# A four-layer decoder on eight Trainium2 cores: the local layer as one pipeline over token tiles, and small-head attentions that take their scores twice

## The chip, the cores and the metric

The kernel runs on the eight cores of one Trainium2 chip. Four cores share one of the two batch elements. Each of the four computes the layers spoken of here for all 512 tokens by itself; the cores don't talk to each other. Time is microseconds on the device, of the slowest core. Engines: PE (TensorE), DVE (VectorE), ACT (ScalarE), POOL (GpSimd), and SP, which only issues transfers here.

## The reference

Twelve sublayers (four times self attention, cross attention, feed-forward) over x of 512 tokens by 128 features. Four of them are touched:

- `L1_attn`: self attention, 16 heads of 8 features, 512 queries by 512 keys, no mask: `softmax(q k^T / sqrt(8)) v`, no output product.
- `L1_xattn` and `L2_xattn`: cross attention of the 512 tokens over 154 context tokens, 16 heads of 8, the first with a causal mask. Biases on every product, and an output product.
- `L1_ffn` (the local layer): six depths, and at each depth

```
x = x + attn(shift(x)) ; x = x + ffn(layernorm(shift(x)))
attn: q,k,v = shift(x) @ Wqkv (128 -> 3*1024), 16 heads of 64
      q,k = l2norm * gain, rotated with a scale that depends on the position
      windows of 32 queries see their own 32 keys and the 32 before (masked band), times 8
      softmax, times v, all heads joined @ Wo (1024 -> 128)
ffn:  a, gate = xn @ W1 (128 -> 2*341); (a * gelu(gate)) @ W2
```

`shift` moves the upper half of the features by one token. So a tile of 128 tokens needs of the other tiles only the token and the 32 keys and values just before it.

## The kernel before

x lies as `xT`: features on partitions, 512 tokens as four tiles of 128 (`TILES`). Work is written as stages (`Core.stage`): in a stage each engine has a list of instructions in program order, tied by semaphores, and no engine enters the next stage before all have left this one. Within a stage the order of each engine's list is written out by hand; there is no planner.

**Local layer** (`l1_ffn`, from L2114). Each of six depths runs four stages one after the other, each over all four tiles:

- `local_projections` (L1753). Per tile, queries and keys (L1793: two products of 512 columns each), values per window of 64 tokens (L1802: eight products per tile, so that the values lie ready on the partitions that the windows need, every token in two windows). ACT squares (L1854), copies values (L1864); DVE multiplies by the cosine and sine tables (L1918 to L1923), sums squares per head (L1924) and inverts lengths (L1907, L1909); POOL adds the two parts (L1953) and scales by the inverse length (L1784, L1948); PE turns queries and keys to feature-major (L1808), and ACT copies them out (L1776, L1869). Keys go into a buffer with a zero half per head, so one product takes two heads at once.
- `local_attention` (L1961). Eight units (4 tiles by 2 groups of 8 heads): the band mask as a bf16 product (L1989), scores (L1994: 16 products per unit, 32 query columns as weights, 128 moving columns, four of them side by side in four column strips), maximum (L2076), subtract (L2080), exp (L2055), row sums (L2086), turn (L2004), copy (L2060), times values (L2013), divide (L2095), turn again (L2022), copy (L2064), output product (L2032). At its end x and the shifted copy are renewed (L2097, L1717, L1715).
- `normalise` (L378) and the feed-forward stage (L2165 to L2198): 512 columns at a time.

**Small-head attentions.** `narrow_attention` (L1446) goes over (heads, token tile) steps: scores with the queries on the partitions (L1516), maximum by DVE (L1589), exp by ACT (L1563), turn by PE (L1525), copy of the turned probabilities shared by ACT and DVE (L1490), times values (L1531). In `l1_attn` queries and keys are split in three bf16 parts and stacked by head through device memory (`stack_heads`, L1376) before the first score. In the cross attentions the keys are copied 16 times, each masked to one head (L1682, L1690).

## Time and profile before

| | |
|---|---|
| runs without the profiler | 1588.81, 1589.09, 1589.53 us; median 1589.09 |
| profiled execution | 1590.98 us, span of its slowest core 1589.2 us |
| spans of the cores | 1571.2 to 1589.2 us |
| busy, slowest core | PE 79%, PE weight load 50%, DVE 55%, ACT 49%, POOL 16% |
| local layer | 514 to 1143 us of the span |
| `L1_attn` inner part / `L1_xattn` / `L2_xattn` | 336 to 434 / 451 to 500 / 1335 to 1382 us |

The span is from the first to the last instruction of a core. Busy time of PE counts overlapping matmuls by their modelled ends, so a PE that shows busy is not at its peak. A fp32 product shows as two matmul records, a fp32 transposition as one.

### The profile page before, as it was taken

The numbers are of one execution on the slowest core, as the hardware profiler recorded it, in microseconds if no ns is written. First come the engines' busy times: TensorE is split into PE (matmuls) and PEld (weight loads), VectorE is DVE, ScalarE is ACT, GpSimd is POOL, SyncE is SP. The second block draws the span as 40 slices with busy tenths as digits, with TensorE's granted clock in tenths as the row PEclk, the third lists the DMA queues.
The fourth block names the chain that finished last, engine by engine and source line by source line (L and its number), as shares of the span: only waits on it lengthen the run. The fifth ranks groups of instructions, "written<-read, shape, count | busy, mean of one in ns | idle before, by whom it ended". The sixth has DMA issues, their size and how long they took to land. (4 is left out here: it accounts for less than half of the span.)

```text
span 1589.2 us, 25220 instructions; the slowest of 8 cores (1571.2 to 1589.2 us)
## 1 busy us (share of the span) xinstructions
PE 1248.5 (79%) x8792; PEld 801.0 (50%) x8792; DVE 876.4 (55%) x1999; ACT 786.6 (49%) x1452; POOL 248.1 (16%) x140
## 2 busy tenths in 40 slices
PE   4796889947888888898888978888832787968864
PEld 1785656625465364373553734635510445536753
DVE  4432436637734964857739658487242893434342
ACT  3212332226755845846648467475431785624332
POOL 1310000000050701604207024051000000001010
PEclk8775779968978998999989999999855897968885
DMA  2000045010000020010200201000038411300000
GB/s 55 11 1 1 1 143 131 1 43 37 1 1 1 1 85 1 18 68 1 85 1 0 85 1 58 28 0 29 1 104 228 144 54 34 132 0 0 1 1 2
DMA packets 41982, 63.25 MB, mean 40 GB/s; under 512 B 7191, under 2 KB 33553, under 8 KB 40545
## 3 DMA queue, kind: packets, MB, share of 16 engines
q1 hardware_dynamic: 40625, 61.14, 12.8%
q8 instruction: 72, 1.18, 0.3%
q10 hardware_dynamic: 1232, 0.50, 0.2%
q14 instruction: 53, 0.43, 0.1%
HBM read 50.55 MB, written 11.08 MB: 39 GB/s over the span
## 5 line engine op out<-in xcount | busy, mean ns | idle before, releaser
L1953 POOL TENSOR_TENSOR cosed<-cosed,sined 128x1024 f32<-128x1024 f32 (+1 forms) x48 | 106.8, 2224 | 390.4 <-DVE sined L1923 390.4
L1525 PE MATMUL ps<-work,prob 128*128 128x128 f32 (+1 forms) x768 | 124.0, 288 | 17.5 <-ACT prob L1563 8.3
L1525 PEld LDWEIGHTS ps<-work,prob 128*128 128x128 f32 (+1 forms) x768 | 97.9, 151 | 59.2 <-ACT prob L1563 36.4
L1864 ACT COPY values<-ps 64x512 f32<-64x512 f32 x192 | 111.3, 580 | 6.9 <-PE ps L1802 5.0
L1793 PE MATMUL ps<-Wqkv,shifted 128*128 128x512 f32 x192 | 95.7, 628 | 17.2 <-PEq L145 12.4
L1589 DVE TENSOR_REDUCE top<-ps 128x1 f32<-128x512 f32 (+1 forms) x128 | 72.8, 581 | 63.8 <-PE ps L1516 63.8
L1802 PE MATMUL ps<-Wqkv,shifted 128*64 128x512 f32 x384 | 103.2, 638 | 3.8 <-ACT values L1864 3.8
L1563 ACT ACTIVATE prob<-ps,top 128x154 f32<-128x154 f32 (+1 forms) x192 | 83.8, 494 | 22.0 <-DVE top L1589 21.5
L1516 PE MATMUL ps<-keys,queries 72*128 72x512 bf16 x128 | 53.4, 427 | 44.1 <-DMA keys<-keys_parts 26.2
L1808 PE MATMUL ps<-work,cosed 128*128 128x128 f32 x384 | 58.9, 302 | 34.0 <-ACT keys L1776 15.9
L1490 ACT COPY turned<-ps 128x512 f32<-128x512 f32 (+1 forms) x128 | 73.8, 578 | 23.3 <-PE ps L1525 22.9
L1808 PEld LDWEIGHTS ps<-work,cosed 128*128 128x128 f32 x384 | 46.4, 154 | 75.4 <-POOL cosed L1784 31.4
L1436 POOL MEMSET values<- 77x1024 f32 (+1 forms) x3 | 3.7, 1235 | 482.8 <-PEq L145 482.8
L1793 PEld LDWEIGHTS ps<-Wqkv,shifted 128*128 128x128 f32 x192 | 34.4, 197 | 69.6 <-issue 54.3
L1918 DVE TENSOR_TENSOR cosed<-ps,table 128x1024 f32<-128x1024 f32 x48 | 56.4, 1176 | 14.1 <-ACT square L1854 14.1
L1854 ACT ACTIVATE square<-ps 128x1024 f32<-128x1024 f32 x48 | 49.2, 1024 | 29.2 <-PE ps L1793 28.5
L2095 DVE TENSOR_TENSOR out<-ps,sums 128x512 f32<-128x512 f32 x48 | 33.2, 692 | 45.9 <-PE ps L2013 45.1
L1280 ACT ACTIVATE gated<-ps 128x512 f32<-128x512 f32 x36 | 21.5, 597 | 74.4 <-PE ps L1237 74.4
L1924 DVE TENSOR_REDUCE lengths<-square 128x16 f32<-128x1024 f32 x48 | 58.0, 1209 | 0.0
L2055 ACT ACTIVATE prob<-prob 128x512 f32<-128x512 f32 x48 | 30.3, 631 | 55.1 <-DVE prob L2080 55.1
L445 DVE RECIPROCAL std<-std 128x2 f32<-128x2 f32 (+2 forms) x36 | 6.0, 165 | 92.0 <-ACT std L433 92.0
L1907 DVE TENSOR_SCALAR lengths<-lengths 128x16 f32<-128x16 f32 x48 | 54.5, 1136 | 0.0
(535 smaller groups left out, 2851.4 us busy)
## 6 DMA issues: line engine op xcount, KB each, us to landing
Wqkv<-in_L_ffn_Wqkv SPq DMA_DIRECT2D x6, 1536.0 KB, 9.6
relative<-rows SPq DMA_DIRECT2D x32, 288.0 KB, 5.2
window<-relative SPq DMA_DIRECT2D x16, 512.0 KB, 6.9
table<-in_c_xpos SPq DMA_DIRECT2D x6, 512.0 KB, 8.1
Wo<-in_L_ffn_Wo SPq DMA_DIRECT2D x6, 512.0 KB, 5.1
gate<-in_L_ffn_gate SPq DMA_DIRECT2D x9, 256.0 KB, 8.1
up<-in_L_ffn_up SPq DMA_DIRECT2D x9, 256.0 KB, 8.2
down<-in_L_ffn_down SPq DMA_DIRECT2D x9, 256.0 KB, 8.8
```

The lines of the kernel that those rows point to most:

```text
L1490: copy(turned[:, quad % 2, h % QUAD:h % QUAD + G, :, P * t:P * t + P], turned_at(i)).then_inc(done, 1)
L1525: mm = nc.tensor.transpose(turned_at(i)[:, g, k, :], prob[:, i % PR, g, a:a + m], core.const["ident"])
L1563: ins = nc.scalar.activation(prob[:, i % PR, g, :], src[:, g, :], ACT.Exp, bias=top[:, i % PR, g:g + 1])
L1589: nc.vector.reduce_max(best, score(i), AX, negate=True).then_inc(max_found, 1)
L1793: mm = nc.tensor.matmul(made(kind)[:, BLK * half:BLK * half + BLK], xs[:, WIN + P * t:WIN + P * t + P], Wqkv[:, INNER * kind + BLK * half: ...
L1802: mm = nc.tensor.matmul(value(b)[LOOK * odd:LOOK * odd + LOOK].rearrange("p (c d) -> p c d", c=WC), xs[:, WIN * b:WIN * b + LOOK], W_value ...
L1808: mm = nc.tensor.transpose(back[:, P * c:P * c + P], cosed[:, s % 4, P * c:P * c + P], core.const["ident"])
L1864: ins = nc.scalar.copy(v[half, b, :, odd, :], value(b)[half].rearrange("p (c d) -> p c d", c=WC))
L1907: nc.vector.tensor_scalar(one, one, 1e-12, None, ALU.max).then_inc(floored, 1)
L1918: nc.vector.tensor_tensor(by_head(cosed[:, s % 4, :]), a, tab(0, 0, D64), ALU.mult)
L1924: nc.vector.reduce_sum(lengths[:, kind, t, :], by_head(square[:, kind, :]), AX).then_inc(summed, 1)
L1953: nc.gpsimd.tensor_tensor(cosed[:, s % 4, 0:width], cosed[:, s % 4, 0:width], sined[:, 0:width], ALU.add).then_inc(added, 1)
```

## The change

Three parts, and small constants with them.

**1. The local layer becomes one stage.** The 6 depths by 4 tiles are 24 tiles in a row. Step s works on four of them at once: `a = s` (products, squares, rotation), `b = s-1` (turn heads, scores, maximum, exp), `c = s-2` (turn probabilities, times values, output product), `e = s-3` (layer norm and feed-forward). There are 27 steps, and steps 3 to 23 carry all four. Each engine's list is a loop over steps; the order inside a step is fixed:

```
tensor: project(a, 0), turn_heads(b, 0), turn_heads(b, 1), centre(e), turn_heads(b, 2), turn_heads(b, 3),
        variance(e), project(a, 1), spread_std(e), turn_probs(c, 0), turn_probs(c, 1), widen(e),
        apply(c), project_values(a), scores(b), narrow(e), project_out(c)
scalar: make_square(a, 0), copy_heads(b, 0), copy_heads(b, 1), square_centre(e), table Sqrt,
        copy_heads(b, 2), copy_heads(b, 3), root_std(e), table Gelu, make_square(a, 1), shift_norm(e),
        copy_probs(c, 0), copy_probs(c, 1), take_gelu(e), table Sqrt, root_lengths(a), copy_y(c),
        copy_values(a), table Exp, take_exp(b)
vector: sum_probs(c), take_rotations(a, 0), scale_probs(c), invert_std(e), gain_norm(e), sum_squares(a, 0),
        take_rotations(a, 1), sum_squares(a, 1), gate(e), invert_lengths(a), take_max(b), add_ffn(e),
        subtract_max(b), add_attention(c)
gpsimd: add(a, 0), add(a, 1), scale(a, 0), shift(e), scale(a, 1)
```

This is the list of calls of one step, of which each stands under `if live(...)` for its tile. The calls that differ in shape from before:

```
+            def scores(u):
...
+                for odd in range(2):
+                    nc.tensor.matmul(core.bank(2 + odd), ident, band[...], start=True, stop=True)
+                for c in range(WC):
+                    for j in range(PER_TILE):
+                        for odd in range(2):
+                            mm = nc.tensor.matmul(core.bank(2 + odd)[WIN * j:WIN * j + WIN, LOOK * c:LOOK * c + LOOK],
+                                                  q[half, c, WIN * j:WIN * j + WIN], k[half, c, WIN * b:WIN * b + LOOK], ...)
...
+            def apply(u):
...
+                for i in range(4):
+                    for j in range(PER_TILE):
+                        for low in range(2):
+                            for odd in range(2):
+                                mm = nc.tensor.matmul(core.bank(6 + odd)[D64 * low:D64 * low + D64, ...],
+                                                      by_window[half, u % 2, j, D64 * m:D64 * m + D64], turned[half, m, WIN * j:WIN * j + WIN], ...)
...
+            def project(s, kind):
...
+                if depth(s) and kind == 0:
+                    pe.wait_ge(x_shifted, 2 * (s - TILES + 1))
+                if kind:
+                    pe.wait_ge(rotated, 2 * s + 1)
+                elif s:
+                    pe.wait_ge(values_copied, s)
```

Keys lie by head on 64 partitions, without zero halves; a tile's 1024 scores per query fill two banks. In `apply` the values are the weights (64 by 64) and 32 turned probabilities move. Exp is taken in PSUM in place, and the probabilities are divided before they are turned, so the second turn of the outputs goes. Values are one product of all 128 tokens (two matmuls of 512 columns); ACT copies them, SP stores the tile (512 KB) to device memory and loads it back by window, every token twice (two loads of 512 KB):

```
+                sp.dma_start(scratch.ap()[WIN + P * tile(s):WIN + P * tile(s) + P, :], values[:, s % 2]).then_inc(values_stored, 16)
+                sp.wait_ge(values_stored, 16 * (s + 1))
+                if s >= 2:
+                    sp.wait_ge(y_done, s - 1)
+                for odd in range(2):
+                    dst, src = of_windows(s, odd)
+                    sp.dma_start(dst, src).then_inc(windows_loaded, 16)
```

The weights of the next depth are loaded into second buffers at a depth's first tile (Wqkv, gains) and last tile (Wo, W1, W2, vec). The rotation table stays on the chip; POOL multiplies it by the gains once per depth.

**2. `narrow_attention` gives way to `strip_attention`** for `L1_attn` and both cross attentions. Heads lie in 32-row strips (four heads of 8 features each); queries are masked to one head of each strip. A unit is (head group, key or token tile, strip). Scores are made with the queries on the partitions only to find the maximum; 8 rows of spare features then carry the negated maximum, and the scores are made a second time with the keys on the partitions, less the maximum already, so exp gives the turned probabilities at once:

```
+            def scores(u):
...
+                    mm = nc.tensor.matmul(score(u)[:, w, :], qm[strip(r), g, P * t:P * t + P], kT[strip(r), 0:nk], ...)
...
+            def turned_scores(m):
...
+                r = (r + 2) % 4
...
+                mm = nc.tensor.matmul(turned(m), km[strip(r), g, first:first + rows], qx[strip(r), g, :], start=True, stop=True)
...
+            for u in range(n + U + LAG):
+                if u < n:
+                    scores(u)
+                if U <= u < n + U and u % U == 2:
+                    turn_max(u // U - 1)
+                m = u - U - LAG
+                if m >= 0:
+                    turned_scores(m)
+                    if m % 4 == 3 and m >= 7:
+                        sum_values(m // 4 - 1)
```

With n = 64 and U = 16 in `L1_attn` and n = 32 and U = 8 in the cross attentions. Each of the two score products has 32 rows of weights, in fp32; the two kinds use three PSUM banks each. DVE takes one maximum per unit and ACT one exp per unit, of 128x512 or 77x512. The stage before it (`strip_operands`) has four masked copies on ACT, four on DVE, and two memsets on POOL of 128x2048.

**3. What goes with it.** The three-part bf16 split and the trip of heads through device memory in `L1_attn` go; the 16 masked key copies in the cross attentions go (L1682, L1690); POOL's clearing of `keys` and `values` during `L1_xattn` goes. Host-side layouts of Wqkv, Wo and gains change to fit.

## Rows read from the trace of the kernel before

**Rows 1.** Page, part 1: busy time of each engine in the whole span.
```profile
PE 1248.5 (79%) x8792; PEld 801.0 (50%) x8792; DVE 876.4 (55%) x1999; ACT 786.6 (49%) x1452; POOL 248.1 (16%) x140
```

**Rows 2.** Windows: stretch, length; busy per engine (instructions); granted clock, DMA share, GB/s.
```profile
514.00:1143.00 629.00, 544.21 (x5076) 312.83 (x5076) 425.69 (x630) 389.65 (x624) 184.54 (x90) 0.94 0.09 29
621.00:671.00 50.00, 40.73 (x161) 16.55 (x161) 42.95 (x54) 39.33 (x61) 30.75 (x15) 0.97 0.00 1
671.00:705.00 34.00, 33.81 (x642) 26.92 (x642) 22.27 (x40) 15.26 (x26) 0.00 (x0) 1.00 0.29 100
705.00:727.00 22.00, 16.87 (x51) 8.94 (x51) 7.01 (x13) 10.50 (x21) 0.00 (x0) 0.84 0.00 1
336.00:434.00 98.00, 68.41 (x448) 40.67 (x448) 63.49 (x116) 62.06 (x103) 1.80 (x1) 0.83 0.09 33
451.00:500.00 49.00, 44.59 (x272) 29.97 (x272) 23.18 (x56) 37.23 (x102) 22.79 (x7) 0.93 0.01 2
```

**Rows 3.** Timeline: the first scores of `L1_attn`.
```profile
354.15 1.87 PE L1516 MATMUL ps<-keys,queries 72*128 72x512 bf16 x4 [18.65 <-DMA keys<-keys_parts]
```

**Rows 4.** Groups, 336 to 434 us (`L1_attn`).
```profile
L1589 DVE TENSOR_REDUCE top<-ps 128x1 f32<-128x512 f32 x64 | 42.3, 685 | 22.9 <-PE ps L1516 22.9
L1563 ACT ACTIVATE prob<-ps,top 128x512 f32<-128x512 f32 x64 | 42.0, 688 | 18.4 <-DVE top L1589 17.9
```

**Rows 5.** Timeline of a projection tile: start, length, engine, line, instruction (idle before, releaser).
```profile
630.85 1.98 PE L1793 MATMUL ps<-Wqkv,shifted 128*128 128x512 f32 x4 [0.78 <-DVE sined L1923]
...
632.87 1.02 ACT L1854 ACTIVATE square<-ps 128x1024 f32<-128x1024 f32 x1 [0.70 <-PE ps L1793]
...
633.46 1.16 DVE L1918 TENSOR_TENSOR cosed<-ps,table 128x1024 f32<-128x1024 f32 x1
...
634.53 0.68 DVE L1922 TENSOR_TENSOR sined<-ps,table 128x512 f32<-128x512 f32 x1
635.13 0.68 DVE L1923 TENSOR_TENSOR sined<-ps,table 128x512 f32<-128x512 f32 x1
...
635.73 1.21 DVE L1924 TENSOR_REDUCE lengths<-square 128x16 f32<-128x1024 f32 x1
635.89 2.36 POOL L1953 TENSOR_TENSOR cosed<-cosed,sined 128x1024 f32<-128x1024 f32 x1 [0.37 <-DVE sined L1923]
...
636.85 1.43 DVE L1907 TENSOR_SCALAR lengths<-lengths 128x16 f32<-128x16 f32 x1
...
638.72 1.90 POOL L1948 TENSOR_TENSOR cosed<-cosed,lengths 128x1024 f32<-128x1024 f32 x1 [0.47 <-DVE lengths L1909]
```

**Rows 6.** Timeline of the local attention and what follows it.
```profile
672.18 0.39 PE L1989 MATMUL ps<-band,ident 128*128 128x512 bf16 x1
...
672.50 1.08 PE L1994 MATMUL ps<-keys,q 128*32 128x128 f32 x32
...
675.64 0.57 ACT L2060 COPY turned<-ps 128x512 f32<-128x512 f32 x1
...
703.89 2.00 PE L2032 MATMUL ps<-q,Wo 128*128 128x128 f32 x16
...
704.70 1.28 ACT L210 ACT_TABLE_LOAD   x1
...
705.99 0.20 ACT L210 ACTIVATE spare<-work 128x1 f32<-128x1 f32 x1
```

**Rows 7.** Groups, 514 to 1143 us: busy, mean ns of one, idle before them.
```profile
L1994 PE MATMUL ps<-keys,q 128*32 128x128 f32 x1536 | 52.2, 276 | 0.2 <-issue 0.2
...
L1994 PEld LDWEIGHTS ps<-keys,q 128*32 128x32 f32 x1536 | 39.0, 109 | 13.6 <-issue 13.6
...
L1802 PEld LDWEIGHTS ps<-Wqkv,shifted 128*64 128x64 f32 x384 | 21.7, 140 | 59.6 <-issue 33.5 <-ACT values L1864 26.2
```

**Rows 8.** Page, part 6: transfers, KB each, median us from issue to landing.
```profile
Wqkv<-in_L_ffn_Wqkv SPq DMA_DIRECT2D x6, 1536.0 KB, 9.6
...
window<-relative SPq DMA_DIRECT2D x16, 512.0 KB, 6.9
```

More of the change, by code:

```diff
@@ L1696, in narrow_cross, with l1_xattn @@
         normalise(core, core.xT, [(core.const["centre"], core.xT), (W["Wo"], qT)], XBLOCKS, bias=centring.out)
-def l1_xattn(core, mem):
-    k, v = core.local = core.buffer(mem, [P, H16, WIN + S], "keys"), core.buffer(mem, [P, BLOCKS, WC, 2, D64], "values")
-    narrow_cross(core, "L1_xattn_", True, [v[LOOK:P, :, :, 0, :], v[0:LOOK, :, :, 1, :], k[D64:P, 0::2], k[0:D64, 1::2],
-                                           k[0:D64, 0::2, 0:WIN], k[D64:P, 1::2, 0:WIN]])
+def l1_xattn(core):
+    narrow_cross(core, "L1_xattn_", True)
 def l2_xattn(core):
     narrow_cross(core, "L2_xattn_", False)
-def shift_tokens(copy, xs, x, shifted, halves):
-    for half in halves:
-        if half:
-            copy(xs[D64:P, WIN + 1:WIN + S], x[D64:P, 0:S - 1]).then_inc(shifted, 1)
-        else:
-            copy(xs[0:D64, WIN:WIN + S], x[0:D64, :]).then_inc(shifted, 1)
 def rotate(core, units):
@@ L2102, in l1_ffn_weights @@
 def l1_ffn_weights(core, mem):
     io = core.io
-    Wqkv, table, gains = (core.buffer(mem, s, n) for s, n in (([P, 3 * INNER], "Wqkv"), ([P, 2, 4, 2, D64], "table"), ([P, 2, 2, D64], "gains")))
-    def loads(depths, d):
-        return [(table, io["c_xpos"]), (Wqkv, io["L1_ffn_Wqkv"][depths][d]),
-                (gains, io["L1_ffn_gains"][depths][d].unsqueeze(0).broadcast_to([P, 2, 2, D64]))]
-    core.fetch("l1f", core.consts(mem, "band") + loads(slice(0, 1), 0))
-    return Wqkv, table, gains, loads
+    D = lambda n, d: io["L1_ffn_" + n][d]
@@ L2114, in l1_ffn @@
+    core.fetch("l1f", core.consts(mem, "band") + [(base, io["c_xpos"])] + for_tokens(0) + for_ffn(0))
+    return base, gains, Wqkv, Wo, W1, W2, vec, for_tokens, for_ffn
 def l1_ffn(core):
-    nc, io = core.nc, core.io
+    nc = core.nc
     x = core.xT
-    D = lambda n: io["L1_ffn_" + n]
+    STEPS = DEPTH * TILES
+    SCORES, VALUES, FFN = 1, 2, 3
+    PARTS = [(j, min(P, DI - P * j)) for j in range(3)]
     with ExitStack() as mem:
@@ new lines, in l1_ffn @@
+        tile, depth = lambda u: u % TILES, lambda u: u // TILES
+        live = lambda u: 0 <= u < STEPS
+        tokens = lambda u: slice(P * tile(u), P * tile(u) + P)
+        made_in = core.bank(0, 2)
+        by_head = lambda a: a.rearrange("p (h d) -> p h d", h=H16)
+        score = core.bank(2, 2)
+        four = lambda i: core.bank(i).rearrange("p (c q) -> p c q", c=4)
+        small = lambda i: core.bank(5)[:, P * i:P * i + P]
+        per_head = lambda a: a.unsqueeze(2).broadcast_to([P, H16, D64])
@@ L2778, in network @@
         core.own = sb([P, M], "own")
-        c = {n: sb(list(io["c_" + n].shape)) for n in ("ident", "mean", "centre", "cols", "headmask", "modulo32")}
+        c = {n: sb(list(io["c_" + n].shape)) for n in ("ident", "mean", "centre", "cols", "strips", "modulo32")}
         core.const.update(c)
-        core.spare = sb([P, 64], "spare")
+        core.spare = sb([P, 160], "spare")
         def consts(m, *names):
@@ L2809, in network @@
                 core.reserve(tag, where, make)
-            if layer is l1_xattn:
-                layer(core, local)
-            else:
-                layer(core)
+            layer(core)
             if layer in until:
```

982 lines of the change are left out of this document (572 added, 410 removed).

## The prediction

> **What bounds the kernel now.** I read the page first. No engine is full over the span; PE shows 79% and everything else about half [rows 1], so the time is set stage by stage, and the second view is the windows of the stages that the change touches [rows 2]. The local layer takes 629 us of 1589, six depths of 105 us, or 26.2 us per tile and depth. Its three kinds of stage have different limits. Projections (50 us per depth): DVE 43, PE 41, ACT 39, POOL 31 us busy. Attention (34 us): PE alone is full, DVE 22, ACT 15. Norm and feed-forward (22 us): DVE 7, ACT 10.5, PE 17, at a granted clock of 0.84, a chain in which everyone waits for someone. Over the layer DVE is busy 426 of 629 us and ACT 390: two thirds. What one stage leaves idle another could use, if they ran together; that is what the change does. In `L1_attn` (98 us) DVE and ACT are busy 63 and 62 us, in `L1_xattn` (49 us) 23 and 37, and `L2_xattn` is like it (47 us). In `L1_attn` neither is full; PE waits 18.65 us for the first score's operands [rows 3], and later ACT waits 17.9 us in all for DVE [rows 2, 4]. Third I read the timelines for single durations [rows 5, 6].
>
> **Local layer: work of one full step.** A step does all the work of one tile. Durations:
>
> PE. One projection kind is four records of 512 columns, 1.98 us in all, of which the next product overlaps the tail of 0.28 (L1793) [rows 5, 7]: 1.72. Three kinds (queries, keys, and values, which were eight products with 64 columns of weights per tile): 5.2 us. Sixteen records of 128 columns take 2.00, one per 0.11 (L2032) [rows 6]. 24 transpositions at 0.11: 2.6. Feed-forward and norm on 128 columns: 24 records at 0.11: 2.6. Output product, 16 records: 1.7. Band: two of 0.21: 0.4. That is 12.5.
>
> Scores and `apply` have no equal in the trace. Each is 64 products, 128 records. Four column strips side by side are there: 32 records of 128 columns in 1.08 us, of which 0.28 is the length of one [rows 7], so four records per 0.11 us (L1994) [rows 6]. In scores a record moves 64 columns: 0.053 us of array time. With four side by side that is 32 groups by 0.055, 1.75 us; with eight (the two halves of the rows too) 0.9. `apply` moves 32 columns but loads 64 columns of weights; a load of 64 takes 0.031 us longer than one of 32 [rows 7], so about 0.06 us per load. Four quarters side by side: 32 groups by 0.06, 1.9 us; if only two go side by side 3.8. Lower and upper ends for the two together: 2.8 and, at the pace of one record per 0.026 us which the trace never beats over a long run (0.81 us for 31) [rows 6], 6.7. I take 1.75 and 2.4, near the row with four strips. Changes of shape between strips and whole array show as some 0.1 us between records of different kinds (the band starts at 672.18, the first score at 672.50, where 0.21 would do [rows 6]); six per step, 0.6. PE in all: 17.3 us.
>
> The Trainium skill, page "TensorEngine Tiling (Array Packing)", Key Properties, says that a change of tiling mode drains the engine. The 0.1 us above agrees with a short drain; were it a whole record's 0.28 at each change, the step would be 1 us longer.
>
> ACT. Two squares 2.04, four head copies 2.3, two probability and two output copies 2.3, values 1.02, exp over 1024 about 1.05 (as the square), norm and gelu pieces some 2.4, and four table loads with their dummy, 1.48 each: 5.9 [rows 5, 6]. Sum 17.0. Before, 390/24 = 16.2: the loads per tile eat what the fewer copies save.
>
> DVE. Two rotations 2.35 each (1.07, 0.60 and 0.68 by their starts), four passes over 1024 by reductions at 1.12 to 1.21, two products over 1024 at 1.1 each, small ones 2.0, and the floor of the lengths, 1.43 where POOL is at work (L1907) [rows 5]: 15.0; before 426/24 = 17.7. POOL: 2 x 2.36 + 2 x 1.90 and two small copies: 9.5 of room for 21.
>
> **The loop that sets a step.** No engine fills it, so I walked one step, t from the start of the first projection. Projection to 1.95; square 2.0 to 3.0; rotation 3.05 to 5.4; second projection 5.5 to 7.4 (PE turns heads in between). ACT meanwhile: two copies (4.2), two norm pieces (4.7), table (6.2), two copies (7.4), root (7.6), table (9.1), and only then the second square, to 10.1, which had been ready since 7.4. Second rotation to 12.5. On PE: probabilities turned by 9.2, feed-forward in from 10.5 (it waits for `shift_norm` behind that square) to 12.0, `apply` to 14.4, values to 16.2, band and scores to 18.5, last result at 18.8. DVE: maximum to 20.1, `add_ffn` 20.4. POOL: two dependent copies that renew the shifted x of this tile for the next depth, no row shows their size; I take 1.2 (0.6 to 2.0), 21.6. There the next step's projection starts, which waits for them, as tile s needs tile s-4 of the depth before. The other way round (subtract 21.5, exp 22.6, sum of probabilities 23.9, next rotation) gives 20.9, so the first decides: **21.6 us per step**, against 26.2 now.
>
> 21 full steps: 454. The six partial ones, walked the same way: step 0 has only products, squares and rotations (second rotation to 11.0, values to 12.7, their copy to 13.8): 14; step 1 adds scores and maximum: 15; step 2 `apply`: 18; step 24 lacks the products: 16; then 12 and 12 for output product, norm and feed-forward with their tables: 87. Local layer 541 against 629: **88 us saved**. With the lower ends (scores and `apply` 1.4 less, POOL 0.6 less) 19.6 per step: 130 saved; with the upper ones (2.6 and 0.8 more) 25.0: 17 saved.
>
> Values through device memory: the copy is done at 17 of step s, and `apply` of that tile starts at 12.0 of step s+2: 38 us of room. A store of 512 KB and two loads of 512 KB at 6.9 us each take about 21 one after another, and at a depth's first tile Wqkv stands ahead of them in SP's queue, 9.6 us more [rows 8]. Hidden, with 7 us left; without that cover the step would be as long as half the trip.
>
> **Small attentions.** `L1_attn`: the head goes from 18 us [rows 3] to about 4.3: four masked copies of 128x512 on ACT and on DVE side by side, each at 0.57 to 0.69 as the copies and passes of rows 4 and 6 (2.8 at most), and POOL's two memsets beside them, bounded by one pass of 1024 elements for POOL, 1.90 [rows 5], each: 3.8, and half a microsecond for the stage. Then 84 loop rounds. In the first 20 only DVE works, one maximum per 0.65 us (0.69 long [rows 4]; passes of 512 start 0.60 apart where one follows another (L1922, L1923) [rows 5]): 13. In the other 64 ACT takes an exp per 0.65 us [rows 4], and every fourth round PE adds four products with values, which take all rows for 0.85 us: 0.85 a round in all, 54. End 2.5. Sum 74 against 98: 24 saved. This needs the score products of different 32-row strips to run side by side: one takes 0.85 us by itself, and two are due per round. The trace has no row of it; bounds: all four side by side 0.43 per round, hidden; one after another 1.7. I take side by side, as column strips do [rows 6]. Cross attentions: head 3.5 as now, 12 rounds of a maximum over 308 at 0.55, 32 rounds at 0.8, 4 for a PE at half clock in the beginning and for the end: 40 and 39 against 49 and 47: 17 saved. Together 41 (range 60 to a loss).
>
> **Sum.** 1591 (profiled execution; 1589.2 span and 1.8 around it) - 88 - 41 = 1462; the median lies 1.9 below the profiled one: **1460 us**.
>
> **Rivals.**
>
> - Pace of short matmuls. If a record cannot start more often than every 0.026 us in the mean, scores and `apply` are 3.3 each: 2.5 us more per step; over 22.5 steps (the partial ones hold one and a half more such pairs) 56 us: 1516. For it: the row with the densest records has just this pace. Against it: four times 128 columns side by side explain that pace as well, and with fewer columns it would be shorter. The page "TensorE: Matmul & The Clock Gate" of the Trainium skill (Part 1) states just such a floor, some 25 ns from start to start however few the columns; by it the time is this rival's.
> - The loop is longer by in-order waits that the walk misses (ACT's tables ahead of a square, DVE's floor locked by POOL, PSUM-to-PSUM passes of DVE slower): 26 us per step, 99 more: 1559. For it: the second square already waits 1.7 us in the walk.
> - Row strips take turns on the array. Then `L1_attn` is 128 passes of 0.85 and 16 of values, 132 us in place of 74; the cross attentions are 18 and 19 longer; `apply` goes two at a time (load and pass 0.08 a record, halved: 5.1 us) and scores 2.6: 3.5 per step, 79. Sum 1460 + 58 + 37 + 79 = **1634, slower**. It decides from a loss of 129 on, at which the strips overlap by less than about a quarter.
> - Windows come late: at a trip of 52 us in place of 31 the step is 26, 1559. Against: 9% DMA share in the layer now [rows 2].
> - No change: only by losses that happen to add up to 129.
>
> **Numbers.** Forecast 0.61, pace 0.14, longer loop 0.11, late windows 0.03, strips in turn 0.09, no change 0.02. A measurement of this kernel tells about 0.2% (3 us) from nothing. Faster 0.89, same 0.02, slower 0.09. Range 1400 (19.6 per step and 60 us off the attentions would be 1398) to 1560 (takes in pace and loop).
>
> **What would show it.** Two projections of the same kind one step apart are 21.6 us apart in full steps; at 24 or more with records of scores 26 ns apart, the pace rival. The wait ahead of the first projection of a step is for POOL. The second square starts just after a Gelu table load. `apply` never waits for a DMA. Score products in `L1_attn` start less than 0.5 us apart; at 0.85 the strips take turns. Exp in `L1_attn` runs at 0.8 to 0.9 us a unit. The forecast is wrong if the local layer is not between 495 and 610 us.

## The result, and the profile after

The changed kernel takes **1583.33 us** (median of 6 runs, 1579.54 to 1585.43) beside 1588.95 for the kernel before on the same chip: ratio 0.9963, 95% interval 0.9947 to 0.998. The change is clear of noise but small, 0.4%. The forecast was 1460, with a range from 1400 to 1560. The profiled execution took 1585.43 us, its span is 1583.6. Some executions of every kernel are slower on one die by some per cent; ratios here and below compare the others.

The page of the changed kernel, parts 1 and 2:

```profile
PE 1257.3 (79%) x11796; PEld 811.8 (51%) x11796; DVE 802.9 (51%) x1900; ACT 727.0 (46%) x1346; POOL 278.4 (18%) x198
...
PE   4796889969979986888888888888344878868864
...
PEclk8775779967965557899999999998755995568885
```

TensorE (PE) has as large a share of busy time as in [rows 1]. The last line tells more: the granted clock stands at 5 tenths, the lower of the two levels (1.2 of 2.4 GHz), in slices 13 to 15 and in 34 and 35, among others; those five hold the two cross attentions. The windows of the stages (columns as in [rows 2]):

```profile
336.00:436.00 100.00, 87.37 (x404) 32.35 (x404) 49.94 (x90) 40.82 (x72) 3.83 (x2) 0.81 0.00 1
449.00:581.00 132.00, 125.06 (x376) 50.10 (x376) 23.90 (x55) 25.32 (x42) 2.69 (x2) 0.51 0.00 0
593.00:1122.00 529.00, 441.68 (x8016) 319.14 (x8016) 370.03 (x576) 376.76 (x670) 230.70 (x148) 0.96 0.36 100
1308.00:1378.00 70.00, 61.82 (x272) 28.56 (x276) 21.29 (x49) 23.48 (x40) 2.69 (x2) 0.52 0.29 93
```

They are `L1_attn`, `L1_xattn`, the local layer and `L2_xattn`. Beside [rows 2] the local layer fell from 629 to 529 us. `L1_attn` takes 99 to 100 for 98; `L1_xattn` 132 for 49, with TensorE busy 125 of them at half clock; `L2_xattn` 70 for 47. Counted without gaps, from the last exp of one attention to the table load ahead of the next one's exps and so on, the differences are: up to the last exp of `L1_attn` +5 us, from there to `L1_xattn` -6, in it +79, from there to `L2_xattn`, with the local layer, -104, in it +22, behind it -2. Sum -6. **The pipeline saved a little more than was forecast, and the cross attentions gave it back.**

In `L1_xattn` the masked part repeats this (timeline of TensorE: start, length, line, instruction):

```profile
487.23 0.43 PE L1694 MATMUL ps<-ident,mask 128*77 128x128 bf16 x2
487.45 0.34 PE L1672 MATMUL ps<-mask,ident 128*128 128x154 bf16 x1
487.72 0.88 PE L1673 MATMUL ps<-kT,q_of_group 32*128 32x154 f32 x2
488.53 0.31 PE L1672 MATMUL ps<-mask,ident 128*128 128x154 bf16 x1
488.76 0.62 PE L1673 MATMUL ps<-kT,q_of_group 32*128 32x154 f32 x1
488.77 1.13 PE L1691 MATMUL ps<-q_less_max,k_of_group 32*77 32x512 f32 x1
...
489.70 1.05 PE L1691 MATMUL ps<-q_less_max,k_of_group 32*77 32x512 f32 x1
490.69 0.43 PE L1694 MATMUL ps<-ident,mask 128*77 128x128 bf16 x2
```

One round lasts 490.69 - 487.23 = 3.46 us, and TensorE waits for nobody. The rounds without the masks L1672, the other half, take 2.29. Between the products on 32 rows stand mask products on all 128 (L1672, L1694). Each of them starts when the strip products are through, and the next strip starts behind it. So most of the time one strip works where four have room.

### The profile page after: what moved, and what is told of

It reads as the page before. It is cut to its first block and busy times, and to the rows that moved or that the text cites. A ratio compares the mean times of both kernels' runs of the same rounds, so it can differ in the third digit from the quotient of the medians.

```text
span 1583.6 us, 30415 instructions; the slowest of 8 cores (1567.6 to 1583.6 us)
## 1 busy us (share of the span) xinstructions
PE 1257.3 (79%) x11796; PEld 811.8 (51%) x11796; DVE 802.9 (51%) x1900; ACT 727.0 (46%) x1346; POOL 278.4 (18%) x198
## 5 line engine op out<-in xcount | busy, mean ns | idle before, releaser
L1738 ACT ACTIVATE prob<-ps 128x512 f32<-128x512 f32 (+1 forms) x128 | 71.9, 595 | 196.1 <-PE ps L1694 99.8
L1691 PE MATMUL ps<-q_less_max,k_of_group 32*128 32x512 f32 (+1 forms) x256 | 141.4, 891 | 7.7 <-ACT prob L1738 4.5
L2373 POOL TENSOR_TENSOR rows<-rows,sined 128x1024 f32<-128x1024 f32 x48 | 113.0, 2354 | 185.5 <-DVE sined L2277 185.5
L1673 PE MATMUL ps<-kT,q_of_group 32*128 32x154 f32 (+1 forms) x384 | 128.3, 617 | 13.8 <-PEq L146 12.5
L1751 DVE TENSOR_REDUCE negated<-ps 128x1 f32<-128x512 f32 (+1 forms) x128 | 71.1, 582 | 122.7 <-PE ps L1673 122.5
L1999 PE MATMUL ps<-Wqkv,shifted 128*128 128x512 f32 x192 | 98.6, 638 | 23.5 <-DVE sined L2277 19.2
L1673 PEld LDWEIGHTS ps<-kT,q_of_group 32*128 32x128 f32 x384 | 72.2, 290 | 57.0 <-issue 29.3
L2368 POOL TENSOR_TENSOR rows<-rows,lengths 128x1024 f32<-128x1024 f32 x48 | 91.1, 1901 | 13.7 <-DVE lengths L2251 12.1
L2275 DVE TENSOR_TENSOR rows<-ps,table 128x1024 f32<-128x1024 f32 x48 | 58.8, 1224 | 34.6 <-ACT square L2160 34.6
L2103 PE MATMUL ps<-xn,W 128*128 128x128 f32 (+1 forms) x288 | 42.1, 301 | 25.6 <-ACT xn L2187 25.5
L2027 PE MATMUL ps<-work,rows 128*128 128x128 f32 x384 | 54.5, 276 | 3.3 <-ACT queries L2183 2.1
L2007 PE MATMUL ps<-Wqkv,shifted 128*128 128x512 f32 x96 | 50.7, 653 | 7.1 <-DVE sined L2277 7.1
L2027 PEld LDWEIGHTS ps<-work,rows 128*128 128x128 f32 x384 | 43.7, 141 | 20.9 <-issue 11.9
```

Source lines behind the costliest of these rows:

```text
L1673: mm = nc.tensor.matmul(score(u)[:, w, :], qm[strip(r), g, P * t:P * t + P], kT[strip(r), 0:nk], start=not masked, stop=True, skip_group_c ...
L1691: mm = nc.tensor.matmul(turned(m), km[strip(r), g, first:first + rows], qx[strip(r), g, :], start=True, stop=True)
L1738: nc.scalar.activation(prob[:, m // 4 % 3, r, :], turned(m), ACT.Exp).then_inc(probs_ready, 1)
L1751: nc.vector.reduce_max(nm[:, g, per_unit * a:per_unit * a + per_unit, at], score(u), AX, negate=True).then_inc(max_found, 1)
L1999: mm = nc.tensor.matmul(core.bank(half), xs[:, depth(s) % 2, WIN + P * tile(s):WIN + P * tile(s) + P], Wqkv[:, depth(s) % 2, first:first + ...
L2027: mm = nc.tensor.transpose(core.bank(bank)[:, P * c:P * c + P], rows[:, (2 * u + side) % 4, P * (4 * part + c):P * (4 * part + c) + P], co ...
```

## The experiments

**The local layer alone, and with strips in `L1_attn`.** The first takes the three attentions from the kernel before, the second only the two cross attentions:

```diff
-        strip_attention(core, S, SELF_KEYS, kT, strip_operands(core, mem, qT, kT, v, False), o)
+        (q, k), fetch_heads, arrived = stack_heads(core, mem, qT, kT)
...
+        narrow_attention(core, 1, S, SELF_KEYS, lambda h, t: (q[:, h, P * t:P * t + P], k[:, h, :]), values, o,
...
-    narrow_cross(core, "L1_xattn_", True)
+    wide_cross(core, "L1_xattn_", True)
-    narrow_cross(core, "L2_xattn_", False)
+    wide_cross(core, "L2_xattn_", False)
```

> The changed local layer alone; all three small-head attentions as before. Theory (strips cost what the pipeline saved): the local layer stays at 529 us, L1_attn at 98, L1_xattn at 49, L2_xattn at 47, and the time is 1589 - 97 = about 1492 us. Rival (the pipeline gives back part of its gain elsewhere, for instance in the stages after it or by a lower clock of the whole chip): more than 1510 us, with stages outside the four longer than in the kernel before.

> The changed local layer and strips in L1_attn; both cross attentions as before. Theory: L1_attn takes 99 us with strips and 98 without, so this is within 3 us of the kernel with the local layer alone, about 1493. Rival (strips in L1_attn slow the stages behind them by the clock that they leave): over 1500, L1_xattn over 52.

Measured: **1481.36 us** and 1482.75, ratios to the kernel before 0.9299 (0.9277 to 0.9321) and 0.9312 (0.929 to 0.9333). So the pipeline is worth 7% by itself, the first time is 11 us below the expected 1492, and strips in `L1_attn` change nothing that these runs can tell. No kernel of this document is faster than the first beyond noise. Windows of the first:

```profile
451.00:496.00 45.00, 41.34 (x251) 28.51 (x252) 23.21 (x56) 34.67 (x98) 0.95 (x1) 0.92 0.00 1
514.00:1043.00 529.00, 442.14 (x8021) 319.76 (x8022) 371.02 (x578) 379.25 (x675) 231.18 (x151) 0.95 0.38 100
```

The wide `L1_xattn` runs at a granted clock of 0.92. The local layer has the same busy times as in the changed kernel; both windows hold one whole layer.

**The mask left out.**

```diff
-    narrow_cross(core, "L1_xattn_", True)
+    narrow_cross(core, "L1_xattn_", False)
```

> The changed kernel with the causal mask of L1_xattn left out (this part of the output is another). Theory (two causes: the mask products, over all rows, stand between the strip products and keep them one at a time; and TensorE stays at 1.2 GHz): without the mask L1_xattn costs what L2_xattn does, 65 to 68 us instead of 131, the kernel 1520, the granted clock still 0.5 there. Rival (the clock is all of it): L1_xattn changes by less than 20 us.

Measured: 1526.47 us. From the table load to the last exp `L1_xattn` takes 62.0 us in place of 120.5, the same as `L2_xattn` (62.0). The mask products cost 58 us, and their own lengths are only a part of it: by the starts in the rows above, 0.22 us for the pair L1694 in each of 32 rounds and 0.50 for the two L1672 in 16 of them, an estimate of 15 us. What is left over the wide version's 41.5 and 39.8 us, some 21 in each cross attention, stands under the clock of 0.50, which stayed as expected.

**Whole-array products among the strips**, and four of 512 columns in each head:

```diff
+                if u % U not in (2, 3):
+                    nc.tensor.matmul(maxima[:, 0:P], core.const["ident"], core.xT[:, 0:P], start=True, stop=True)
```

> The changed kernel with added products over the whole array whose results nobody reads: four of 512 columns in the head of each strip attention, and one of 128 columns in nearly every round of its loop. Theory (strip products leave TensorE at 1.2 GHz; whole-array products bring 2.4): granted clock over 0.9 in the three stages, L1_attn 80 us, L1_xattn 80, L2_xattn 42, the kernel 1487. Rival (the strips do not overlap for another reason, such as the waits between the three banks, and the lower clock is a consequence of an engine that waits): the added products cost 0.2 to 0.4 us each, the stages are as long or 15 us longer, the kernel 1585 to 1620.

Measured: 1779.96 us, 196 slower than the changed kernel, where even the rival had 37 at most. `L1_attn` alone, from table load to last exp, went from 90.6 to 225 us:

```profile
353.21 0.80 PE L1731 MATMUL ps<-work 128*128 128x128 f32 x2
353.93 2.07 PE L1678 MATMUL ps<-kT,q_of_group 32*128 32x512 f32 x2
355.94 0.80 PE L1731 MATMUL ps<-work 128*128 128x128 f32 x2
```

A period of 2.73 us per strip product, against 2.86 for three of them before. The added product (L1731) is short; what it costs is the overlap. It is the mask's mechanism, made by hand in another layer. The clock didn't rise by it: it is 0.55 in the mean from 345 to 567 us, while the changed kernel is back at 1.00 from about 375 us on. So the theory of this run was wrong, and a part of its 134 us in `L1_attn` is the clock.

**Strips alone on TensorE.** No other engine takes part:

```diff
+            whole(16, N)
+            strips(16, N, 1)
+            whole(16, N)
+            strips(32, N, 2)
+            whole(16, N)
+            strips(64, N, 4)
+            strips(64, 154, 4)
+            whole(16, N)
+            for i in range(12):
+                strips(4, N, 4)
+                whole(1, P)
+            for i in range(12):
+                strips(1, N, 4)
+                mm = whole(1, P)
```

> The kernel with the local layer alone, and ahead of L1_xattn a stage in which TensorE works without a wait, in ten sections: 16 whole-array fp32 products of 512 columns, 16 strip products on one strip, 16 whole, 32 strips on two in turn, 16 whole, 64 on four in turn, 64 of 154 columns on four, 16 whole, 12 times four strips and one whole product of 128 columns, 12 times one strip and one whole. Theory (strips overlap if nothing of another shape stands between; the array's share in use decides the clock): whole 0.85 us each at 2.4 GHz; one strip 0.85 each or, once the clock falls, 1.7; two 0.43, four 0.21 to 0.25 with the clock kept; four of 154 columns 0.07; a whole product after four strips costs about 1 us for each group, after one strip about 1.2 us. Rival (the strips themselves are run at 1.2 GHz whatever stands around them): 0.43 for four in turn, and the granted clock 0.5 in all strip sections. Second rival (a wait, not the strips, lets the clock down): granted clock 1.0 in all sections, one strip at 0.85.

The windows, of TensorE only (length, busy, granted clock):

```profile
466.80:473.00 6.20, 6.20 (x14) 0.89 0.00 0
473.00:489.80 16.80, 16.80 (x20) 0.50 0.00 0
...
506.50:520.40 13.90, 13.90 (x65) 1.00 0.00 1
...
534.40:552.50 18.10, 18.10 (x257) 1.00 0.01 2
...
566.40:584.30 17.90, 17.90 (x121) 1.00 0.00 1
584.30:588.00 3.70, 3.70 (x12) 0.95 0.00 0
588.00:614.00 26.00, 26.00 (x40) 0.50 0.00 0
```

In order: with one strip TensorE falls to 1.2 GHz although it is busy without a gap; two in turn (32 products in 13.9 us, 0.43 each) hold 2.4; four in turn hold it (64 products of 512 and 64 of 154 columns in 18.1; the first 64 take 13.7, 0.21 each); four strips and a whole product hold it at 1.49 us a group; one strip and a whole product lose it, and the pair goes from 1.47 to 2.72 us. So the strips do run side by side, and a busy share of 100% did not keep the clock where they came one at a time. A product of another shape ends the overlap and costs something of its own: 1.49 is 0.41 more than four strips at 0.21 and a whole product of 128 columns at 0.22 (a quarter of 0.87), and 1.47 is 0.38 more than 0.87 and 0.22, both estimates from these windows. The theory held but for the sizes of the last two sections: about 1 us was expected for the group with four strips, and 1.2 for the one with one.

**A warm start, and more strips.** Eight whole-array products of 512 columns run in the head, up to the first score; the second kernel has them too and adds one strip product in each second round:

```diff
+            for i in range(8):
+                nc.tensor.matmul(core.bank(7), core.const["ident"], core.xT, start=True, stop=True)
```
```diff
+                if u % U not in (2, 3) and u % 2 == 0:
+                    nc.tensor.matmul(maxima, core.const["ident"][strip(3)], core.xT[strip(3)], start=True, stop=True)
```

> The changed kernel with eight whole-array products of 512 columns in the head of each strip attention, up to the first score. Theory A (strip products let the clock fall): it starts at 2.4 GHz and is at 1.2 soon after, L1_xattn and L2_xattn within 5 us of 131 and 66. Theory B (they only began cold and cannot climb, but hold what they are given): granted clock 1.0 through the stages, L1_xattn 75, L2_xattn 42, L1_attn 85, the kernel 1490.

> The changed kernel, with the eight whole-array products in the heads and, in every second round of the strip attentions, one more strip product of 512 columns on a strip that the round does not use, whose result nobody reads: more work on TensorE, the rest of the schedule the same. Theory (the clock follows the share of the array that works; two strips side by side held 2.4 GHz, one did not): granted clock over 0.9 in L1_attn and L2_xattn, L2_xattn 42 to 50 us instead of 66, L1_attn 85 to 90 instead of 99; L1_xattn, where the masks let only one strip work, gains less than 30 of its 131. Rival (the clock is low because the engine waits between rounds, whatever works in them): clocks as before, the stages 0 to 10 us longer.

Measured: 1588.97 and 1646.22 us. The first begins at a granted clock of 1.0, which is 0.56 in the stretch from 350 to 360 us; `L1_xattn` and `L2_xattn` take 118.6 and 59.9, two less each. So theory A held: a warm start is lost. The theory of the second missed: `L2_xattn` takes 69.8 in place of 62.0, at a clock of 0.56, `L1_attn` 105 in place of 91 and `L1_xattn` 142 in place of 120.5. More work in the strips did not bring back the clock, and in two of the three stages cost more than the 10 us that even its rival allowed.

**The rounds alone.** The products of the rounds in their order and shapes, with no wait for another engine:

```diff
+                whole(12)
+                rounds(32, False, KT, 308)
+                whole(12)
+                rounds(32, True, KT, 308)
+                whole(12)
+                rounds(64, False, P, N)
```

> The kernel with the local layer alone, and ahead of L1_xattn a stage in which TensorE alone runs the products of the strip attentions' rounds, in their order and shapes but with no wait for another engine: 12 whole-array products of 512 columns, 32 rounds of L2_xattn (two scores of 154 columns on one strip, one of 512 on another, four value products in each fourth round), 12 whole, 32 rounds of L1_xattn (the same with the mask products: one ahead of each score in half of the rounds, two behind each product of 512 columns), 12 whole, 64 rounds of L1_attn. Theory (the order of shapes does it: whole-array products between strips make the strips go one at a time, and one strip at a time lets the clock fall): L2's rounds 0.5 us each at granted clock 1.0, L1_xattn's 1.2 us if the clock holds and 2.3 if it falls, and it falls; L1_attn's 0.55 to 0.65 at 1.0. Rival (the engine's own work holds 2.4 GHz in all three; the clock of the kernel falls by the waits for ScalarE and VectorE): granted clock 1.0 in all, L1_xattn's rounds 1.2 us.

Rounds of `L2_xattn` (four of them and their values), of `L1_xattn` early and late (masked rounds), and of `L1_attn`:

```profile
478.35 2.04 PE L1914 MATMUL ps<-work 32*128 32x154 f32 x24
480.31 1.07 PE L1932 MATMUL ps<-work 77*32 77x512 f32 x8
481.31 2.04 PE L1914 MATMUL ps<-work 32*128 32x154 f32 x24
...
514.57 0.52 PE L1914 MATMUL ps<-work 32*128 32x154 f32 x2
...
516.51 0.53 PE L1914 MATMUL ps<-work 32*128 32x154 f32 x2
...
596.09 0.88 PE L1914 MATMUL ps<-work 32*128 32x154 f32 x2
...
599.55 0.88 PE L1914 MATMUL ps<-work 32*128 32x154 f32 x2
...
631.37 2.00 PE L1914 MATMUL ps<-work 32*128 32x512 f32 x16
633.30 1.07 PE L1932 MATMUL ps<-work 128*32 128x512 f32 x8
634.30 2.00 PE L1914 MATMUL ps<-work 32*128 32x512 f32 x16
```

`L2_xattn`'s round is (481.31 - 478.35) / 4 = 0.74 us at a granted clock of 1.00, and `L1_attn`'s 0.73. A masked round of `L1_xattn` takes 516.51 - 514.57 = 1.94 us at 2.4 GHz; then the clock falls by itself, and it is 599.55 - 596.09 = **3.46 us, the very number of the kernel**. The mask products write a PSUM bank of their own here, so it is not that they add to a strip's result that makes the strips wait. The rounds are longer than expected (0.5 us for `L2_xattn`, 0.55 to 0.65 for `L1_attn`, 1.2 and 2.3 for `L1_xattn` at the two clocks). This splits the loss. In `L1_xattn` the order of shapes does everything: no wait for another engine is needed for the low clock or for the 3.46 us. In `L2_xattn` and `L1_attn` TensorE's own work would hold 2.4 GHz, so there the rival was right: the waits for VectorE and ScalarE have a part in it. `L2_xattn` stays at 1.2 GHz from its first to its last round. In its middle four rounds and their values take this in the changed kernel:

```profile
1333.65 1.94 PE L1703 MATMUL ps<-prob,values 77*32 77x512 f32 x8
...
1340.17 1.93 PE L1703 MATMUL ps<-prob,values 77*32 77x512 f32 x8
```

6.52 us, 1.63 a round, where twice 0.74 would be 1.48; TensorE is busy without a gap in the stretch from 1330 to 1360 us. So once the clock is down, TensorE is nearly full at it. In the first rounds only the maxima's scores are at work. That these rounds let the clock down fits the warm start's 0.56, but it was not shown apart from the waits of the later ones: **why the clock falls in `L2_xattn` stays open**.

**Row halves of the local layer.** This run and the next are built on the kernel with the local layer alone (0.9299). In scores and `apply` the loop over the row half was made the outer one:

```diff
-                for c in range(WC):
-                    for j in range(PER_TILE):
-                        b = PER_TILE * tile(u) + j
-                        for odd in range(2):
+                for odd in range(2):
+                    for c in range(WC):
+                        for j in range(PER_TILE):
+                            b = PER_TILE * tile(u) + j
```

> The kernel with the local layer alone, the scores and the products with the values reordered: first all of the upper row half, then all of the lower, where they alternated. Theory (alternating row halves run side by side, which brings 128 records of scores to 1.48 us and of values to 2.07): 2.6 to 2.9 us and 3.5 to 4.1, a step 2.5 to 3.5 us longer, the kernel 60 to 80 us slower than the 1481 of its pattern: 1545. Rival (the pace is set by the start of short records, and the order does not matter): within 5 us of 1481.

Measured: 1551.02 us, ratio 0.9699 against 0.9299. The steps are 22.76 us in the mean, where that kernel has 20.25. `apply` went from 2.07 to 3.81 us, as expected; the scores only from 1.48 to 1.89, where 2.6 was expected: four column quarters side by side, 64 columns each, already start a record every 0.015 us.

**Earlier renewal of x.** The last feed-forward product moves ahead of the scores, its addition ahead of the maximum:

```diff
-                if live(b):
-                    scores(b)
                 if live(e):
                     narrow(e)
+                if live(b):
+                    scores(b)
```

> The kernel with the local layer alone, and in each step the last feed-forward product ahead of the scores on TensorE, its addition ahead of the maximum on VectorE: the shifted x of the next depth is ready about 1.5 us earlier. Theory of the forecast (the step begins when GpSimd has renewed x): each of 21 steps up to 0.7 us shorter, until the loop over maximum, exp and sums decides, 1466. Rival (TensorE is still at the output product then, and the next step begins behind it): no gain, or up to 0.7 us a step longer since the scores come later: 1481 to 1496.

Measured: ratio 0.933 (0.9209 to 0.9451), not to be told from 0.9299. The interval is as wide as the gain that the theory named (15 us), so the steps have to decide: the shortest are 19.59 us in both kernels, where up to 0.7 us less was expected. The step does not begin when GpSimd has renewed x.

**Memsets of the head.**

```diff
-            nc.gpsimd.memset(values, 0.0).then_inc(cleared, 1)
-            nc.gpsimd.memset(nm, 0.0).then_inc(cleared, 1)
+            nc.vector.memset(values, 0.0).then_inc(cleared, 1)
+            nc.vector.memset(nm, 0.0).then_inc(cleared, 1)
```

> The kernel with the changed local layer and strips in L1_attn alone; the two memsets of the head on VectorE, behind its four masked copies, instead of on GpSimd beside them. Theory (GpSimd's memsets keep VectorE's two-input-port copies out: 1.26 us each): the four copies take 4 x 0.35 to 0.65 = 1.4 to 2.6 us instead of 5.0, the memsets 2 x 0.6 to 1.1, the head 1 to 3 us shorter, 1480 to 1482. Rival (the copies are that slow by themselves): the head 1 to 2 us longer.

The changed kernel's head, and this one's:

```profile
336.84 5.04 DVE L1625 TENSOR_SCALAR k_of_group<-kT,work 128x512 f32<-128x512 f32 x4 [0.67 <-DVEq L146]
336.88 1.80 POOL L1618 MEMSET values<- 128x2048 f32 x1 [204.58 <-PEq L146]
338.62 2.08 POOL L1619 MEMSET negated<- 128x2048 f32 x1
```
```profile
347.05 1.92 DVE L1647 TENSOR_SCALAR k_of_group<-kT,work 128x512 f32<-128x512 f32 x4 [0.69 <-DVEq L147]
349.34 1.76 DVE L1648 MEMSET values<- 128x2048 f32 x1 [0.38 <-issue]
```

The four copies take 1.92 us in place of 5.04, so GpSimd's memsets did hold them up. But two memsets of 1.76 and the gaps ahead of them follow on the same engine; the head became about 1 us longer, and the time is 1487.52 (ratio 0.9301 beside 0.9312 with GpSimd's memsets). The theory was right in the mechanism and wrong in the gain.

**Windows loaded twice.**

```diff
-                for odd in range(2):
+                for i, odd in enumerate((0, 1, 0, 1)):
                     dst, src = of_windows(s, odd)
                     sp.dma_start(dst, src).then_inc(windows_loaded, 16)
+                    if odd:
+                        sp.wait_ge(windows_loaded, 64 * s + 32 * (1 + i // 2))
```

> The kernel with the local layer alone; both windows of each tile are loaded twice, one pair after the other, so that the trip of the values through device memory is 6.5 to 8 us longer in each step. Theory (the trip has 20 us and more of room before the product that reads it): within 3 us of 1481. Rival (the room is the 7 us of the forecast, and at a first tile of a depth less): a few steps 1 to 5 us longer, 1485 to 1500; if there is no room, 24 times 6.5 us more.

Measured: 1551.39 us, ratio 0.968 (0.964 to 0.9721) where the same kernel with single loads has 0.9299: some 61 us slower, and by neither reason. `apply` waits for no DMA in the trace either. Where it went (timeline of TensorE inside one group of scores):

```profile
742.13 0.72 PE L2113 MATMUL ps<-keys,queries 64*32 64x64 f32 x49
746.22 1.39 PE L2113 MATMUL ps<-keys,queries 64*32 64x64 f32 x79 [3.36 <-issue]
```

TensorE stops after 49 of 128 records, for 3.36 us, and nothing that the rows show releases it. In the local layer there are 17 such stops of 0.8 us and more, 49.5 us in all; with single loads there are 5, 7.1 us in all. The changed kernel has 6, 9 us in all, for instance this one:

```profile
835.89 0.45 PE L2044 MATMUL ps<-keys,queries 64*32 64x64 f32 x28 [1.45 <-issue]
```

The trace also holds the transfers of the queues that the page calls "instruction", 16 KB at a time. In the first example one of them runs from 743.42 to 744.87, and the products go on at 746.22; in the second from 833.49 to 834.39, and they go on at 835.89. It is so for every stop of 0.8 us and more in the local layer, on all eight cores, of these three kernels: a 16 KB transfer of that queue ends 1.2 to 1.6 us before the products go on. There are 64 such transfers in the layer, one every 8 to 9 us, too few for this to be a coincidence: **in these stops TensorE waits for its instructions.** Doubling the window loads brings more and longer stops on every core (17 to 19, where single loads have 2 to 6). The row halves apart, with single loads and the same products at a slower pace, have one stop on all eight cores together. So both the traffic and the pace of small products count; on which part of the way the instructions are held up, no run shows.

The layer is 60 us longer with the double loads (586 for 525 us from the first projection to the last feed-forward product). The stops are 42 of these; in most of the rest products run longer (from the first projection to the last tile's, TensorE is busy 410 us for 392, at a granted clock of 0.94 for 0.97).

## Why the prediction was wrong

**Near in size, wrong in what closes the loop: the local layer.** Forecast 541 us, measured 529. A full step is 20.44 us in the mean (20 distances between the stores of values from 666.53 to 1075.27) against 21.6; the shortest, half a dozen, are 19.6. One, between its two first projections:

```profile
788.21 2.07 PE L2067 MATMUL ps<-turned,by_window 64*64 64x32 f32 x128
...
792.55 1.48 PE L2044 MATMUL ps<-keys,queries 64*32 64x64 f32 x128
...
794.74 1.99 PE L2079 MATMUL ps<-y,Wo 128*128 128x128 f32 x16
...
795.62 0.28 POOL L2381 COPY shifted<-work 64x128 f32<-64x128 f32 x1 [1.99 <-DVE work L2310]
795.96 0.29 POOL L2383 COPY shifted<-work 64x128 f32<-64x128 f32 x1
...
796.57 1.88 PE L1999 MATMUL ps<-Wqkv,shifted 128*128 128x512 f32 x4
...
797.77 1.23 DVE L2255 TENSOR_REDUCE sums<-ps 128x16 f32<-128x1024 f32 x1
798.49 1.02 ACT L2160 ACTIVATE square<-ps 128x1024 f32<-128x1024 f32 x1 [0.75 <-PE ps L1999]
...
799.54 1.22 DVE L2275 TENSOR_TENSOR rows<-ps,table 128x1024 f32<-128x1024 f32 x1 [0.55 <-ACT square L2160]
```

- Terms: scores 1.48 for 1.75, `apply` 2.07 for 2.4, GpSimd's copies 0.63 for 1.2. These three alone are 1.2 us of the 2.0 between 21.6 and 19.6. The mean is above the shortest by, among others, the stops for instructions, which no term held.
- The pace rival is refuted. The scores' 128 records take 1.48 us, one per 0.012, and with the row halves apart still one per 0.015. The Trainium skill, "TensorE: Matmul & The Clock Gate", Part 1, has some 25 ns between starts of matmuls however few their columns; for small products on different parts of the array these rows differ, and they decide.
- The second square starts just behind a Gelu table load, as forecast (dummy at 785.22, square at 785.33).
- Missed: the wait ahead of the first projection. It isn't for GpSimd, whose copies end at 796.25; the projection stands behind the output product (L2079), which ends as it begins, and moving the renewal of x gains nothing. Nor is it the other loop, which the walk put at 20.9: the sum of the probabilities (L2255) ends at 799.00, and the next rotation (L2275) waits for the square until 799.51, which waited for this very projection. What closes the loop in this step is TensorE's own queue: behind its wait for the normed x (1.16 us, L2103 at 786.68) it works without one to the next projection. So the length came near the forecast by another path than the one it named.
- The windows: 6.5 us each and 3.6 for the store, and `apply` never waits for them. But "hidden" was too simple: more of this traffic means more stops of TensorE.
- The partial steps are 529 - 21 x 20.44 = 100 us, for 87.

**Wrong: the small attentions**, 41 us saved in the forecast, about 100 lost. In the order of its steps:

- The head of `L1_attn`, 4.3 us forecast, is 6.6 (336.5 to 343.1). POOL's memsets were to lie beside VectorE's copies; they held them up (5.04 us for 1.92).
- The 20 rounds of maxima at 0.65 us run at 0.95:

```profile
346.00 6.92 PE L1673 MATMUL ps<-kT,q_of_group 32*128 32x512 f32 x13 [0.74 <-DVE negated L1751]
348.11 1.89 DVE L1751 TENSOR_REDUCE negated<-ps 128x1 f32<-128x512 f32 x3 [0.97 <-PE ps L1673]
350.97 1.29 DVE L1751 TENSOR_REDUCE negated<-ps 128x1 f32<-128x512 f32 x2 [0.97 <-PE ps L1673]
```

  VectorE takes three maxima and then waits 0.97 us for the next three scores, which take 2.08 us side by side at 1.2 GHz; there are three banks. 2.86 us for three. The strips overlap as forecast. The clock, 1.2 GHz here until about 375 us, was in no term of the sum for `L1_attn`. From the first score to the first turned one it is 23.6 us (343.2 to 366.8) for 13.
- The other 64 rounds take 67 us (366.8 to 433.7) for 54, though the clock is 1.00 from about 375 us on. Four rounds and their values take 4.02 us (L1703 starts at 405.37 and 409.39), 1.0 each for 0.85; by TensorE alone, with no waits, the same four take 2.93. The sign "exp at 0.8 to 0.9 us a unit" failed with it. Which of the waits makes the difference was not tried.
- The failing step is **the sum for the cross attentions**: "12 rounds of a maximum over 308 at 0.55, 32 rounds at 0.8, 4 for a PE at half clock in the beginning". The half clock was there, but it lasts to the end of both stages: 0.50 from 460 to 581 and from 1320 to 1378 us. `L2_xattn`, forecast 39, takes 70; a full round takes 1.63 us where 0.8 was written and TensorE alone needs 0.74 at 2.4 GHz. The work itself was in the forecast: it had 0.85 us for a product of 512 fp32 columns on one strip, and 0.89 was measured (7 in 6.2 us), beside 0.87 on all rows (16 in 13.9).
- The causal mask of `L1_xattn` had no price at all. Its products stand on all rows between the strips, cost 58 us, and bring a masked round to 3.46 us and the others of `L1_xattn` to 2.29 where 0.8 was written. The Trainium skill, "TensorEngine Tiling (Array Packing)", Key Properties, says that a change of tiling mode drains the engine; the rows agree, and so do the 0.4 us that a group with a whole product loses in the run of strips alone. The forecast weighed this rule in the local layer, where it is cheap, and not in the layer that changes mode four times a round.
- The rival "row strips take turns" had the right sign for the attentions, a loss of 54 us, but not for the whole: it put the kernel at 1634, slower, and the local layer 79 longer. (Its 132 us for `L1_attn` is 3 more than 144 passes at 0.85, head and end add up to.) It named no cause but the array's own inability. As a property of the array it is refuted (eight products in 1.93 us in `L1_attn`'s rounds alone, 0.24 each, where one by itself takes 0.89); as a result of the order of shapes it is what `L1_xattn` does. The cross attentions at twice their forecast (158 us, 79 more), for masks and clock, would have given 1460 + 79 = 1539: a rival that was not written.
- "No change" had 0.02, since losses would have to add up to 129 by chance. They add up to 123 (1583 - 1460). That a gain of 100 us in one layer and a loss of as much in others nearly cancel is such a chance; the two have nothing to do with each other.

## What to carry to other kernels

Products on row strips pay only as long as nothing of another shape stands between them and several strips work at once; look in the order of TensorE's queue for every mask, transposition and product with values, and price each as the end of the overlap, not by its columns alone. A TensorE that is busy all the time, but on a quarter of its rows, can be at half clock, so read the granted clock of the stage before its busy share. And time the two halves of a change apart: here one half was worth 7% and the other took nearly all of it back.

## What the runs showed of the hardware

- One strip of 32 rows in use without a gap lets the clock fall from 2.4 to 1.2 GHz (0.89, then 0.50 granted); two in turn hold it (1.00), and so do four. The rounds of `L2_xattn`, run without waits behind whole-array work, hold 2.4 GHz (0.74 us each); in the kernel they stay at 1.2 through the whole stage (1.63 us in its middle), and with a warm start they are at 0.92 in the first 6 us and then at 0.50.
- Four strip products of 512 fp32 columns in turn take 0.21 us each, where one alone takes 0.89.
- A whole-array product of 128 columns between single strip products brings the period of a pair to 1.47 us at 2.4 GHz and 2.72 at 1.2; between groups of four strips the group takes 1.49 us at 2.4 GHz.
- 128 small products on two row halves and four column quarters take 1.48 us, 0.012 each; with the halves one after the other 1.89.
- Beside two memsets on GpSimd four VectorE copies of 128x512 took 5.04 us, without them 1.92.
- TensorE stops for 0.8 to 5.8 us within runs of small products, and goes on 1.2 to 1.6 us after a 16 KB transfer of the instruction queue has ended: 17 stops and 49.5 us with the windows loaded twice, 5 stops and 7.1 us with single loads.
